# A decayed neighbour sum on one core: group products 5 and 12 steps behind, late normalisation in two accumulator banks, finer early loads and GpSimd pieces

**Profiler page.** One profiled execution on the slowest core, in us unless ns is written; L12 is line 12 of the kernel. 1 busy time (PEld: TensorE's weight loads), 2 busy tenths in 40 slices (PEclk: granted clock), 3 DMA queues, 4 the chain that ended last, 5 costly groups with the idle time before them and its releaser, 6 DMA issues.

```text
span 247.4 us, 5949 instructions
## 1 busy us (share of the span) xinstructions
PE 224.8 (91%) x2433; PEld 180.7 (73%) x2433; DVE 203.5 (82%) x572; ACT 163.6 (66%) x278; POOL 43.4 (18%) x75
## 2 busy tenths in 40 slices
PE   4498499989799998999999979999999989999994
PEld 1286366766578876888888858888888768888874
DVE  3359389999988898888888888888888988888855
ACT  2047456666577775777777757777777757777770
POOL 6315787069910000000000000000000000000000
PEclk9999979999999999999999999999999999999999
DMA  6999999998857997999997996999979988920001
GB/s 185 304 357 390 331 401 388 379 349 332 295 189 239 339 341 291 311 361 371 355 346 240 346 338 200 372 356 360 343 256 333 339 321 277 376 89 3 1 3 42
DMA packets 41736, 70.82 MB, mean 286 GB/s; under 512 B 6701, under 2 KB 36909, under 8 KB 41709
## 3 DMA queue, kind: packets, MB, share of 16 engines
q1 hardware_dynamic: 40262, 69.36, 79.5%
q0 software_dynamic: 240, 0.79, 0.8%
q10 hardware_dynamic: 1207, 0.29, 0.5%
HBM read 69.39 MB, written 1.05 MB: 285 GB/s over the span
## 4 chain that ended last, share of the span: by engine, by line
PE 75%; DVE 16%; DMA 3%; SPq 2%; POOL 2%; issue 1%; ACT 0%; POOLq 0%
PE acc_ps L561 30%; PE cnt_ps L554 22%; PE tr_ps L537 21%; DVE mask_t L383 6%; DVE mask_t L376 5%; DMA adj_sb<-in_adj 3%; DVE sums L437 2%; SPq L167 1%; DVE stat L403 1%; PE acc_ps L521 1%; DVE stat L397 1%; SPq L162 1%; PE acc_ps L510 0%; POOL sup L250 0%; POOL sp L254 0%
## 5 line engine op out<-in xcount | busy, mean ns | idle before, releaser
L328 ACT ACTIVATE wts<-cnt_ps 128x512 int16<-128x512 f32 x264 | 157.6, 597 | 67.0 <-PE cnt_ps L554 66.9
L376 DVE TENSOR_SCALAR mask_t<-tr_ps 128x512 bf16<-128x512 bf16 x256 | 107.9, 422 | 32.7 <-PE tr_ps L537 17.6
L561 PE MATMUL acc_ps<-sp,wts 128*128 128x192 bf16 x1056 | 128.9, 247 | 2.7 <-DVE sums L437 2.7
L537 PEld LDWEIGHTS tr_ps<-ident_h,adj_sb 128*128 128x128 bf16 x1056 | 82.6, 100 | 38.4 <-issue 4.5
L537 PE MATMUL tr_ps<-ident_h,adj_sb 128*128 128x128 bf16 x1056 | 104.0, 222 | 5.2 <-DMA adj_sb<-in_adj 5.2
L554 PE MATMUL cnt_ps<-mask_t,cnt_w 128*128 128x512 bf16 x248 | 95.3, 384 | 5.4 <-DVE mask_t L383 5.0
L561 PEld LDWEIGHTS acc_ps<-sp,wts 128*128 128x128 bf16 x1056 | 84.7, 98 | 4.4 <-DVE sums L437 3.9
L383 DVE TENSOR_SCALAR mask_t<-wts 1x512 bf16<-1x512 int16 x248 | 81.0, 327 | 0.5 <-ACT wts L328 0.5
L554 PEld LDWEIGHTS cnt_ps<-mask_t,cnt_w 128*128 128x128 bf16 x248 | 24.3, 98 | 11.6 <-DVE mask_t L383 11.2
L308 POOL DMA_DIRECT2D out_x<-out_sb x3 | 1.8, 614 | 134.3 <-DVE out_sb L455 134.3
L437 DVE TENSOR_REDUCE sums<-acc_ps 128x128 f32<-128x384 f32 x16 | 8.7, 543 | 2.1 <-PE acc_ps L561 1.8
(11 more groups left out here) (50 smaller groups left out, 49.6 us busy)
## 6 DMA issues: line engine op xcount, KB each, us to landing
adj_sb<-in_adj SPq DMA_DIRECT2D x54, 1018.0 KB, 7.3
adj_sb<-in_adj SPq DMA_DIRECT2D x8, 1080.0 KB, 7.6
xb<-in_x SPq DMA_DIRECT2D x1, 1024.0 KB, 13.9
adj_sb<-in_adj SPq DMA_DIRECT2D x1, 1016.0 KB, 6.6
out_x<-out_sb POOLq DMA_DIRECT2D x3, 256.0 KB, 5.9
adj_sb<-in_adj SPq DMA_DIRECT2D x1, 512.0 KB, 5.4
adj_sb<-in_adj SPq DMA_DIRECT2D x1, 508.0 KB, 6.6
xs<-in_x SPq DMA_DIRECT2D x1, 448.0 KB, 7.1
```

The lines of the kernel that those rows point to most:

```text
L328: act.activation(unit_rows(wts[:, m % SLOTS], g).bitcast(I16), cnt_ps[:, g], ACT.Relu).then_inc(wts_ready, 1)
L376: dve.tensor_scalar(unit_rows(dst[0:rows], g), tr_ps[g][0:rows, 0:GR], 0.0, None, ALU.not_equal).then_inc(mask_ready, 1)
L537: end = pe.transpose(tr_ps[g][:, i * P:(i + 1) * P], words[:, :, 1], ident_h[:])
L561: end = pe.matmul(acc_ps[:, i // 2, (i % 2) * W3:(i % 2 + 1) * W3], wts[:, m % SLOTS, i * P:(i + 1) * P], sp[:, BLOCKS - n], start=n == 0 ...
```

**Timings so far.**

| what | value |
|---|---|
| median of 3 runs | 249.03 us (248.22 to 249.08) |
| the profiled execution | 249.22 us, span 247.4 us, mean granted TensorE clock 0.991 |
| TensorE busy | 224.8 us (91% of the span), 2433 matmuls |
| VectorE busy | 203.5 us (82%) |
| ScalarE busy | 163.6 us (66%) |
| GpSimd busy | 43.4 us (18%) |
| DMA | 70.82 MB, mean 286 GB/s |

**Computes.**

```python
h = max(layernorm(x), 0)                       # x: 4096 x 64, f32
support = h @ weight                           # weight: 64 x 64
mask = (adj != 0)                              # adj: 4096 x 4096, f32
rank = cumsum(mask, axis=1); deg = rank[:, -1:]
k = minimum(deg, 100)
pos = rank - (deg - k)
w = mask * where(pos > 0, 0.5 ** (k - pos), 0)
out = x + w @ support + bias
```

**Patch.** The lag between count and product becomes 5 steps for group 0 and 12 for group 1, each with its own ring of weights. The sets' work uses only group 1's banks 2 and 3, and sets 1 to 4 are done in steps 2 to 10, one after the other, beside group 0's products. The first set's centring is done by VectorE and its squares by ScalarE before the first step; sets 2 to 4 are centred by VectorE. Until step 12 the transposes run one step ahead in place of two. The first 4 chunks of adj are loaded by single blocks and by pairs, later chunks for both groups at once. GpSimd scales and splits in 16 pieces in place of 6, and adds the bias in 16 in place of 4.

```diff
-    LAG = 6
-    SLOTS = LAG + 2
+    FINE = 4
+    LAGS = (5, 12)
+    SLOTS = [lag + 2 for lag in LAGS]
+    NEAR = 12
...
-    EARLY = 2
-    PIECES = [slice(SETS[EARLY - 1][0], ALL), slice(0, SETS[EARLY - 1][0])]
-    FIRST = 4
-    WARM_UPS = 6
+    PIECES = [slice(SETS[0][0], ALL), slice(0, SETS[0][0])]
+    SPLITS = [(0, ALL - 2, 2), (0, ALL - 4, 2), (0, ALL - 8, 4)]
+    SPLITS += [(e, SETS[e][0] + b, 2) for e in (1, 2, 3) for b in (6, 4, 2, 0)] + [(4, 0, 1)]
+    WARM_UPS = 8
+    H_BANK, SUP_BANK = 2, 3
...
+        def centre(eng, e):
+            eng.wait_ge(mean_step, 2 * e + 2)
+            eng.tensor_tensor(xc[:, of_set(e)], xs[:, of_set(e)], per_row(stat[:, 1, of_set(e)], D), ALU.subtract
+                              ).then_inc(centred[e], 1)
...
-            first_piece(0, 0, 1)
-            first_piece(1, 1, 2)
-            x_rows(1, BLOCKS - 2 * LB, BLOCKS - LB)
-            first_piece(2, 2, CB)
-            x_rows(2, 0, BLOCKS - 2 * LB)
+            columns(0, 0, 0, 1).then_inc(block_landed[0], 16)
+            columns(0, 0, 1, 2).then_inc(block_landed[1], 16)
+            columns(0, 0, 2, 3).then_inc(block_landed[2], 16)
+            x_rows(1)
+            columns(0, 0, 3, 4).then_inc(block_landed[3], 16)
+            x_rows(2)
+            columns(0, 1, 4, 6).then_inc(pair_landed[0], 16)
+            x_rows(3)
...
+            centre(pool, 1)
+            square(1)
             refine(0)
+            split(0)
+            split(1)
+            square(2)
+            split(2)
+            square(3)
+            square(4)
+            refine(1)
+            split(3)
+            split(4)
...
-            split(2, 1, of_set(1))
-            for e in range(2, len(SETS)):
-                square(e)
-            refine(1)
-            for e in range(2, len(SETS)):
-                split(e + 1, e, of_set(e))
+            for k in range(5, len(SPLITS)):
+                split(k)
             pool.wait_ge(small_landed, 32)
-            for s in range(SUPERS):
-                add_bias(s)
+            for i in range(XT // 2):
+                add_bias(i)
...
             def carry(m, g):
                 n = m % ALL
+                if m <= NEAR:
+                    dve.wait_ge(mask_ready, units_to(m + 1, g))
...
             def norm_work(m, g):
                 if (m, g) == (0, 1):
-                    mean(1)
+                    sum_squares(0)
+                    variance(0)
+                elif (m, g) == (1, 0):
+                    mean(1)
                 elif (m, g) == (1, 1):
-                    sum_squares(0)
+                    inverse(0)
+                elif (m, g) == (3, 0):
                     mean(2)
+                elif (m, g) == (3, 1):
+                    centre(dve, 2)
...
             mean(0)
+            centre(dve, 0)
...
             def products(m, g):
-                back = m - LAG
...
+                back = m - LAGS[g]
+                if back >= 0 and (back == 0 or back % ALL):
+                    if back == 0 and g == 1:
+                        pe.wait_ge(sup_ready, len(SETS))
+                    group_product(back, g)
+                other = 1 - g
+                back = (m if g == 1 else m - 1) - LAGS[other]
+                if back > 0 and back % ALL == 0:
+                    pe.wait_ge(acc_read[other], 2 * (back // ALL))
+                    group_product(back, other)
...
             def norm_work(m, g):
...
+                if (m, g) == (0, 0):
+                    pe.wait_ge(w_landed, 32)
+                    multiply_set(0)
+                elif g == 1 and m in (2, 4, 6, 8):
+                    transpose_set(m // 2)
+                elif g == 1 and m in (3, 5, 7, 9):
+                    multiply_set(m // 2)
...
             for m in range(STEPS):
...
                 for g in range(GROUPS):
                     count(m, g)
-                    if m + 2 < STEPS:
+                    if m <= NEAR:
+                        products(m, g)
+                        norm_work(m, g)
+                        transpose(m + 1, g)
+                    else:
+                        if m == NEAR + 1:
+                            pe.wait_ge(mask_ready, units_to(m + 1, g))
+                        if m + 2 < STEPS:
+                            transpose(m + 2, g)
+                        products(m, g)
...
-                for m in range(STEPS - LAG, STEPS):
-                    end = product(m, a // 2, (2 * a, 2 * a + 1))
+                for m in range(STEPS - LAGS[g], STEPS):
+                    end = product(m, g, (a % 2 * 2, a % 2 * 2 + 1))
```

More of the change, by code:

```diff
@@ L67, in decayed_neighbour_layer @@
         mask_tail = sb("mask_tail", [P, ROWS], BF16)
-        wts = sb("wts", [P, SLOTS, ROWS], BF16)
+        wts = [sb(f"wts{g}", [P, SLOTS[g], GR], BF16) for g in range(GROUPS)]
         sp = sb("sp", [P, ALL, W3], BF16)
@@ L94, in decayed_neighbour_layer @@
         warm = sem("warm")
-        x_landed = [sem(f"x_landed{i}") for i in range(3)]
+        x_landed = [sem(f"x_landed{i}") for i in range(4)]
         x_tail_landed = sem("x_tail_landed")
         small_landed = sem("small_landed")
-        piece_landed = [sem(f"piece_landed{i}") for i in range(3)]
-        adj_landed = [[sem(f"adj_landed{g}_{i}") for i in range(BUFS)] for g in range(GROUPS)]
+        block_landed = [sem(f"block_landed{i}") for i in range(CB)]
+        pair_landed = [sem(f"pair_landed{i}") for i in range((FINE - 1) * CB // 2)]
+        adj_landed = [sem(f"adj_landed{i}") for i in range(BUFS)]
         out_landed = sem("out_landed")
@@ L110, in decayed_neighbour_layer @@
         mean_step = sem("mean_step")
-        centred = sem("centred")
+        centred = [sem(f"centred{e}") for e in range(len(SETS))]
+        squared0 = sem("squared0")
         squared = sem("squared")
@@ L152, in _ @@
         def _(sp_):
[L153 to L162, removed]
@@ L164, in x_rows, with columns @@
-            def x_rows(i, b0, b1):
+            def columns(s, k, b0, b1):
+                hi = N - b0 * BC - (1 if b0 % CB else 0)
+                lo = 0 if b1 == BLOCKS else N - b1 * BC - 1
+                end = CW if b0 % CB == 0 else CW - b0 % CB * BC - 1
+                return sp_.dma_start(adj_sb[:, k % BUFS, :, end - (hi - lo):end],
+                                     adj[s * ROWS:(s + 1) * ROWS, lo:hi].rearrange("(p t) c -> p t c", p=P))
+            def x_rows(e):
                 by_block = x[TAIL:N, :].rearrange("(b p) d -> p b d", p=BC)
+                b0, nb = SETS[e]
@@ L174, in _ @@
+            columns(0, 0, 0, 1).then_inc(block_landed[0], 16)
[6 more added lines that the diff above has]
+            x_rows(3)
             sp_.wait_ge(x_zeroed, 2)
             sp_.dma_start(xs[0:TAIL, 0], x[0:TAIL, :]).then_inc(x_tail_landed, 16)
-            for k in range(1, SUPERS * CHUNKS):
-                s, c = k // CHUNKS, k % CHUNKS
[L179 to L194, removed]
@@ new lines, in _ @@
+            for i in range(1, len(pair_landed)):
+                columns(0, 1 + i // 2, CB + 2 * i, CB + 2 * i + 2).then_inc(pair_landed[i], 16)
+            sp_.dma_start(bias_sb[:], bias.rearrange("(a d) -> a d", a=1).broadcast_to([P, D])
+                          ).then_inc(small_landed, 16)
+            sp_.dma_start(xb[:].rearrange("p (s c) -> p s c", s=SUPERS),
+                          x.rearrange("(s p t) d -> p s (t d)", p=P, t=TILES)).then_inc(small_landed, 16)
+            for k in range(FINE, SUPERS * CHUNKS):
+                s0, c0 = (k - BUFS) // CHUNKS, (k - BUFS) % CHUNKS
+                end = s0 * ALL + (BLOCKS if c0 == CHUNKS - 1 else (c0 + 1) * CB - 1)
+                sp_.wait_ge(tr_done, units_to(end, GROUPS - 1))
+                s, c = k // CHUNKS, k % CHUNKS
+                columns(s, k, c * CB, (c + 1) * CB).then_inc(adj_landed[k % BUFS], 16)
@@ L239, in refine, with split @@
                 pool.tensor_tensor(stat[:, 7, at], stat[:, 5, at], stat[:, 4, at], ALU.mult).then_inc(step, 1)
-            def split(k, e, blk):
-                step = split_step
-                pool.wait_ge(norm_step[0 if e < EARLY else 1], 6)
+            def split(k):
+                e, b0, nb = SPLITS[k]
+                blk, step = slice(b0, b0 + nb), split_step
+                pool.wait_ge(norm_step[min(e, 1)], 6)
                 pool.wait_ge(sup_ready, e + 1)
@@ L255, in split, with add_bias @@
                                    ).then_inc(parts_ready, 1)
-            def add_bias(s):
-                piece = xb[:, s * TILES * D:(s + 1) * TILES * D].rearrange("p (t d) -> p t d", d=D)
-                pool.tensor_tensor(piece, piece, bias_sb[:].unsqueeze(1).broadcast_to([P, TILES, D]), ALU.add
+            def add_bias(i):
+                piece = xb[:, 2 * i * D:(2 * i + 2) * D].rearrange("p (t d) -> p t d", d=D)
+                pool.tensor_tensor(piece, piece, bias_sb[:].unsqueeze(1).broadcast_to([P, 2, D]), ALU.add
                                    ).then_inc(x_biased, 1)
```

(148 more changed lines are left out.)

62 lines of the change are left out of this document (13 added, 49 removed).

**Effect.** Faster: a run takes 3.3% less time than it did.

The changed kernel took 240.42 us (median of 4 runs, 239.93 to 241.32) against 248.88 us for the kernel before (4 runs): a ratio of 0.967 with a 95% interval of 0.963 to 0.970, 8.5 us less. The profiled execution took 240.34 us, its span is 238.6 us against 247.4 us.

What follows compares the result with a forecast made beforehand. TensorE was taken to bound the kernel from about 60 us on, with the change acting before that. The terms 2 + 3.5 + 2.6 + 1 - 2 - 1.7 were summed to 5.4 us gained: 243.5 us, range 238 to 249.5 us.

Steps and rivals of the forecast that it cites:

- Carries held up by GpSimd: Units between 40 and 60 us: smaller GpSimd operations hold VectorE's carries up less, 2.6 us gained, about 1 us more at the bias.
- The stop for the last set's centring and the pace after it: Centring queued behind GpSimd's first split: removing the 3.0 us stop and the slower pace after it gains 3 to 4 us.
- The wait for the third block of adj: Loading that block on its own removes a wait of 2.2 us, of which 2 us was counted as gain.
- VectorE's four centrings: First steps: VectorE, taken as the fullest engine there, takes over four centrings, an estimated 2 us added.
- the loop with transposes one step ahead: Before step 12: each carry waits for the next mask, helping make it 251 us; chance of slower by over 0.5%: 0.14.
- 20 more products at the end: End of the kernel: 68 products left in place of 48, 1.7 us added.
- The row ends: No term in the sum: from about 60 us on TensorE was taken to bound the kernel, at 0.79 us a unit.

**Why the prediction was right on the side and small in size.**

243.5 us was forecast, 5.4 us less, and 240.42 us measured, 8.5 us less. The main cause of the measured gain, a little under half of it, is the length of GpSimd's operations. A unit is counted here by the start of ScalarE's instruction that makes its weights. From unit 32 to unit 71, where GpSimd splits the support and adds the bias, the kernel before took 34.65 us and the changed one 30.78 us: 3.9 us. Every kernel with small GpSimd pieces took 30.5 to 30.8 us for these 39 units, whatever its order, and every one with large pieces 33.6 to 34.7 us. The rest is 2.65 us at the start, with the work put off to the end taken out, and 0.6 us at each of three row ends, where a group's sums are read out.

- *Carries held up by GpSimd, priced at 2.6 us and 1 us for the bias.* Right in mechanism, and near in size: while the bias was added, carries of 1.01 to 1.05 us ended 0.14 to 0.15 us after GpSimd operations of 1.27 us, and with operations of 0.44 us the carries took 0.27 to 0.56 us. The stretch gave 3.9 us for the 3.6 forecast: 4.4 us up to unit 50, less 0.5 us behind it, where the small bias pieces still ran on. With large pieces put back into the changed kernel it took 243.02 us, 2.0 us more by the ratios to the kernel before and 2.6 us by the medians. The rest of the 3.9 us came with the new order, in which GpSimd was further ahead by unit 32; it was not taken apart. With small pieces alone in the kernel before it took 246.77 us for 249.40, as VectorE then also waited for a square behind them in GpSimd's queue. The Trainium skill, in the page "SBUF — State Buffer", section "Who interferes with whom", has GpSimd and some VectorE instructions take turns on a port pair, whole instruction by whole instruction, with `tensor_scalar` among those that can want it. The trace agrees: the carry, a `tensor_scalar` from SBUF, is held to GpSimd's end, while the mask, which reads PSUM, keeps its 0.41 us beside the same operations.
- *The stop for the last set's centring and the pace after it, 3 to 4 us.* Right: with that one centring moved ahead of the first split the kernel before took 246.12 us for 249.40, 3.3 us less, and the granted TensorE clock between 30 and 40 us was 1.00 where it had been 0.83.
- *The wait for the third block of adj, 2 us.* This step failed. The wait went, and two others for adj with it (5.2 us in all), but what came instead was 3.0 us for the first set ahead of the first transposes, and 7.1 us for carries up to 40 us. A kernel with the old loads, which still waited 5.8 us for adj, took 238.98 us. It came to unit 10 4.9 us after the changed kernel, but to unit 32 only 0.4 us after it: what the changed kernel wins up to unit 10 is not kept.
- *VectorE's four centrings, -2 us, and the loop with transposes one step ahead, named as the way to slower.* The four centrings took 2.5 us of VectorE. From 20 to 30 us VectorE had been busy for 6.4 us and TensorE for 6.1 us, so that VectorE was hardly the fuller; in the changed kernel VectorE was busy for 9.6 us there, counts waited for carries, and the lead fell from 7.3 us at unit 10 to 4.3 us at unit 32, as such a loop would have it; no run took the centrings or the loop back alone, so what each cost is not shown. The start gave 2.65 us net, where the terms for adj, the stop, the centrings and the end had made 1.8 us.
- *20 more products at the end, -1.7 us.* Right: 5.95 us for 4.30 us.
- *The row ends* were not in the sum, as TensorE was taken to bound the kernel from 60 us on. This step failed too. With both groups 6 steps behind, four sums of 0.54 us fell into four units in a row, and products waited 2.7 us for them in all. With lags of 5 and 12 the sums are apart, and each row end gained 0.6 us, 1.85 us together; lags of 6 and 9 in the kernel before gained the same 0.6 us at each, and no product waited for sums.

So of the 3 us by which the sum fell short, 1.85 us is the term that it left out, 0.85 us the start and 0.3 us the pace while GpSimd works. The start came out near its size although one of its terms, the wait for adj, did not act as told. The larger plan of the change, late sets and a lag of 12, is not what pays. Four edits in the old order (that centring and the squares earlier in GpSimd's queue, small pieces, lags 6 and 9) took 238.98 us, 0.960 of the kernel before with an interval of 0.959 to 0.962, against 0.967 (0.963 to 0.970) for the whole change. Without the squares moved the same kernel took 247.19 us for 248.75 before, as VectorE then stood still for 7.5 us.

**What to carry to other kernels.**

Where VectorE sits in a tight loop, look at the durations of one and the same small instruction: if they end with GpSimd's operations, the length of a GpSimd operation is the price of each collision, and shorter ones pay even where their sum is longer (7.07 us for 5.09 here). Before a queue is cut into more pieces or its consumers are made faster, list which other engine waits for something farther back in it: operations in the wrong place cost 3.3 us in one kernel and a stop of 7.5 us in another. And follow one unit of work by its number through two traces; the busy shares hid what the table of units shows in one column.

**What the runs showed of the hardware that was not expected.**

The holding up seems to work both ways. In the kernel after a GpSimd subtraction of 128x128 took 0.84 us where most of its likes take 0.43 us, while VectorE's centring of two operands in SBUF ran over its start:

```profile
20.42 0.68 DVE L149 TENSOR_TENSOR xc<-xs,stat 128x512 f32<-128x512 f32 x1
...
20.55 0.84 POOL L260 TENSOR_TENSOR sp<-sup,sp 128x128 bf16<-128x128 f32 x1
```

The centring ends at 21.10 us, and the subtraction, alone from there, at 21.39 us. A second pair is like it: a GpSimd subtraction of 128x256 that began 0.08 us after a centring took 1.12 us, where it took 0.67 us in the kernel with small pieces alone. With large pieces put back it was the other way round: two centrings that began while a GpSimd subtraction ran took 1.00 and 0.82 us in place of 0.68 us. The Trainium skill, in the page "SBUF — State Buffer", section "Who interferes with whom", lets a VectorE instruction with two inputs in SBUF contend with GpSimd instructions that read SBUF; these pairs agree, and no run here isolates them. So a step moved from GpSimd to VectorE, as the centrings were, need not be free for the work that stays on GpSimd.
